# A gated recurrence on eight cores: reordering projections, z's products and an estimate's seeding within a step

**Trace summary.** How to read it: one execution, slowest core, us unless ns; L and a number is a source line. 1 busy time by engine, 2 the same in 40 slices (tenths; PEclk the granted TensorE clock), 3 DMA queues, 4 the chain that set the end, 5 groups by cost and what they waited for, 6 DMA issues and landing times.

```text
span 150.6 us, 7218 instructions; the slowest of 8 cores (148.2 to 150.6 us)
## 1 busy us (share of the span) xinstructions
PE 134.0 (89%) x2967; PEld 111.2 (74%) x2967; DVE 114.4 (76%) x680; ACT 75.8 (50%) x430; POOL 3.6 (2%) x7
## 2 busy tenths in 40 slices
PE   7759999999999888999899899999998899998982
PEld 2358998778887777788788778778787676776761
DVE  0545547888787888888788888888787878788873
ACT  3024456645555566554546566454545454545441
POOL 1007000000000000000000000000000000000000
PEclk9975589999999999999999999999999999999998
DMA  5997000000000020000000110000000200000100
GB/s 150 188 302 257 13 0 4 9 4 0 4 4 0 7 74 0 4 7 0 7 4 0 45 34 0 7 4 2 4 4 4 72 4 0 4 4 0 61 4 17
DMA packets 2913, 4.94 MB, mean 33 GB/s; under 512 B 704, under 2 KB 832, under 8 KB 2880
## 3 DMA queue, kind: packets, MB, share of 16 engines
q1 hardware_dynamic: 2880, 4.48, 9.9%
HBM read 3.43 MB, written 1.05 MB: 30 GB/s over the span
## 4 chain that ended last, share of the span: by engine, by line
PE 50%; DVE 24%; ACT 12%; issue 6%; DMA 5%; SPq 1%; DVEq 0%
PE pre L324 16%; PE pre L316 9%; PE pre L354 9%; PE r_ps L332 8%; DVE frames L627 6%; DVE rh_lo L627 6%; DVE rh L627 6%; ACT r_ps L524 5%; DMA c_raw<-c 5%; PE pre L365 3%; PE hh_ps L332 3%; ACT pre L474 3%; DVE q_guess L627 3%; DVE s L627 2%; PE hh_ps L373 1%
## 5 line engine op out<-in xcount | busy, mean ns | idle before, releaser
L324 PE MATMUL pre<-frames,u_hi 128*128 128x48 f16 x1008 | 61.4, 183 | 0.0
L324 PE MATMUL pre<-frames,u_lo 128*128 128x48 f16 x756 | 45.2, 183 | 0.0
L324 PEld LDWEIGHTS pre<-frames,u_hi 128*128 128x128 f16 x1008 | 43.2, 96 | 0.1
L324 PEld LDWEIGHTS pre<-frames,u_lo 128*128 128x128 f16 x756 | 32.4, 96 | 0.0
L544 ACT ACTIVATE hh_ps<-pre 128x32 f32<-128x32 f32 x64 | 11.6, 182 | 26.9 <-PE pre L316 24.8
L332 PE MATMUL r_ps<-frames,u_hi 128*128 128x48 f16 x248 | 16.6, 185 | 5.3 <-DVE frames L627 4.1
L332 PEld LDWEIGHTS r_ps<-frames,u_hi 128*128 128x128 f16 x248 | 10.5, 96 | 13.8 <-DVE frames L627 7.5
L524 ACT ACTIVATE r_ps<-pre 128x32 f32<-128x32 f32 x63 | 11.5, 182 | 17.9 <-PE pre L316 17.9
L316 PE MATMUL pre<-rh_lo,u_hi 128*128 128x16 f16 x252 | 16.3, 173 | 3.0 <-DVE rh_lo L627 2.8
L332 PE MATMUL hh_ps<-frames,u_hi 128*128 128x48 f16 x248 | 16.9, 186 | 2.3 <-DVE frames L627 0.2
L627 DVE SCALAR_TENSOR_TENSOR rh<-r_ps,h_all 128x32 f32<-128x32 f32 x63 | 12.0, 190 | 6.8 <-ACT r_ps L524 4.3
(11 more groups left out here) (60 smaller groups left out, 201.6 us busy)
## 6 DMA issues: line engine op xcount, KB each, us to landing
x_sb<-x_t SPq DMA_DIRECT2D x4, 256.0 KB, 8.4
u_raw<-u SPq DMA_DIRECT2D x3, 256.0 KB, 3.4
c_raw<-c SPq DMA_DIRECT2D x3, 256.0 KB, 7.2
w_raw<-w SPq DMA_DIRECT2D x3, 256.0 KB, 9.1
out<-y_sb SPq DMA_DIRECT2D x3, 256.0 KB, 2.3
out<-y_sb SPq DMA_DIRECT2D x1, 192.0 KB, 2.2
out<-y_sb SPq DMA_DIRECT2D x1, 48.0 KB, 1.5
small_sb<-small SPq DMA_DIRECT2D x1, 19.0 KB, 5.5
```

The lines of the kernel that those rows point to most:

```text
L324: mm = nc.tensor.matmul(out_wide, weights[:, g, k, m * P:(m + 1) * P], framed[name][:, k, part], start=False, stop=False, skip_group_check ...
```

**Starting point.**

| what | value |
|---|---|
| time, median of 3 runs | 152.11 us (152.11 to 152.75) |
| the profiled execution's own time | 152.5 us |
| span of the slowest core in it | 150.6 us |
| TensorE busy | 134.0 us (89%) |
| TensorE weight loads busy | 111.2 us (74%) |
| VectorE busy | 114.4 us (76%) |
| ScalarE busy | 75.8 us (50%) |
| granted TensorE clock, cores | 0.959 to 0.977 |
| starts of the sigmoid of r (L524) | 77.08, 79.04, 81.00, 83.09, 85.18, 87.14, 89.23 us |

**Reference program.**

```python
def step(h, xs):
    xzt, xrt, xht = xs
    z = sigmoid(xzt + h @ U_z + vz)
    r = sigmoid(xrt + h @ U_r + vr)
    hh = tanh(xht + r * h @ U + vh)
    h_new = (1.0 - z) * h + z * hh
    return (h_new, h_new)
# xz, xr, xh = seq @ W_z, seq @ W_r, seq @ W;  vz, vr, vh = video @ C + b
# 64 steps, E = D_IN = 256, 128 sequences; the result is x + the h of every step
```

**Change tried.** Per step, TensorE makes one projection product (instead of two) before it waits for `rh_lo`, and the rest behind u_hi times `rh_lo`. It makes z's four u_lo products behind r's low products instead of ahead of them. On ScalarE, the seeding copy of the hh estimate, made in every fourth step (t % 4 == 2), comes behind `r_guess` instead of ahead of it; the copy of step 0 stays.

```diff
@@ TensorE, for t in range(1, T - 1)
                 times_u_guess(t, H, "rh_hi").then_inc(hh_guess_summed, 1)
                 times_u_framed(t, H, u_hi, "rh_hi")
                 times_u_framed(t, H, u_lo, "rh_hi")
-                project(todo, products[:2])
+                project(todo, products[:1])
                 pe.wait_ge(rh_lo_ready, t)
                 times_u(t, H, u_hi, rh_lo, last=True).then_inc(hh_summed, 1)
-                project(todo, products[2:])
+                project(todo, products[1:])
                 if t > T - CHUNK:
...
                 times_u_framed(t + 1, R, u_hi, "h_hi")
                 times_u_framed(t + 1, R, u_lo, "h_hi")
                 times_u_framed(t + 1, Z, u_hi, "h_hi")
-                times_u_framed(t + 1, Z, u_lo, "h_hi")
                 pe.wait_ge(h_lo_ready, t + 1)
                 times_u(t + 1, R, u_hi, h_lo, last=True).then_inc(r_summed, 1)
+                times_u_framed(t + 1, Z, u_lo, "h_hi")
                 times_u_framed(t + 1, Z, u_hi, "h_lo").then_inc(z_summed, 1)
@@ ScalarE, for t in range(T)
                 nc.scalar.activation(hh, sums(t, H), ACT.Tanh, scale=back_h).then_inc(hh_ready, 1)
 
-                if t == 0 or t % GROUP == GROUP - 2 and t + GROUP < T:
+                if t == 0:
 
                     act.wait_ge(h_made, q_count(t))
-                    seed_guess((t + GROUP - 1) // GROUP, H)
-                if t == 0:
+                    seed_guess(0, H)
                     take_x_hi(1)
...
                     nc.scalar.activation(r_guess[:].rearrange("p m b -> p (m b)"), guess_sums(t + 1, R), ACT.Sigmoid,
                                          scale=back_r).then_inc(r_guess_ready, 1)
+                if t % GROUP == GROUP - 2 and t + GROUP < T:
+                    act.wait_ge(h_made, q_count(t))
+                    seed_guess(t // GROUP + 1, H)
```

**After the run.** Faster: a run takes 1.6% less time than it did.

The changed kernel takes 149.98 us (median, 149.62 to 150.39), the kernel before 152.37 us on the same chip: a ratio of 0.984 (95% interval 0.9819 to 0.9861), so a gain clear of the noise, but under 2%. The granted TensorE clock is 1.00 through the steps of both kernels, so the clock has no part in the difference.

The account below looks back on a forecast made before the run. The steps are serial, so the length of one step sets the end. Gains of 1.3, 0.9 and 0.4 us sum to 2.6 us; 2.2 us was taken, since several paths lie close, giving 149.9 us, between 148.7 and 151.6.

Parts of the forecast that it names:

- The term of the copy: Steps t % 4 == 3 with projections: moving the copy and one projection takes about 0.11 us off each of 12, 1.3 us.
- The term of z's products: Step before those: z's u_lo products hold r's low products by about 0.06 us, in 15 steps, 0.9 us.
- The term of the other seedings: Steps behind the other seedings: may give 0.4 us.
- The floor: Undisturbed step, 1.96 us: nothing to take, since r's low products wait for VectorE's h_lo, not for z's products.
- The way to a slower kernel: All 62 steps: z's sum 0.10 us later, estimates late by 0.05 us in undisturbed steps, 153.2 us; slower had chance 0.07.

**Why the prediction was right, and what it mis-sized.**

Steps are counted from one sigmoid of r to the next. A bank seeding is the copy of v into a PSUM bank on ScalarE, in three steps of each chunk but the last; the x copy is made once in the first two chunks. A quiet step has neither in it or in the two steps before it.

**The main cause.** The change removed no work. It shortened the steps that stood above a floor of 1.96 us, by taking away waits behind work that could as well come later: 62 steps went from 125.25 to 122.66 us, 2.59 us, while the device time fell by 2.39 us, from 152.37 to 149.98 us. With two projections put back ahead of u_hi times rh_lo the steps took 1.19 us more, with the seeding copy put back ahead of r's estimate 0.99 us more, with z's products put back 0.45 us more. The sum, 2.63 us, is near the gain, but the parts are not independent: in the steps t % 4 == 3 they add up to 1.22 us of a gain of 1.46 us, in the steps t % 4 == 2 to 1.15 us where the gain is 0.83 us. The copy moved alone brought 1.41 us.

**The time.** 149.9 us was forecast, between 148.7 and 151.6, and 149.98 us was measured. The terms added up to 2.6 us; the prediction counted on 2.2 us of them, off the 152.11 us known then. The steps gave 2.59 us and the device time 2.39 us, from a median before of 152.37 us. That the numbers are so close is partly luck: one term was right for another cause than the one named.

**The term of the copy was right in size, and its path in part.** The prediction said that the copy delays r's estimate by 0.14 us, that this reaches the next step's u_hi times rh_lo, and that the 12 steps t % 4 == 3 with projections lose 1.3 us by it and by a projection less. They went from 24.91 to 23.58 us, 1.33 us. The copy moved alone, with two projections still ahead, brought 1.24 of these 1.33 us, so the copy was the main cause there and the second projection the lesser part. The 0.14 us are those of a long step; in the quiet steps t % 4 == 2 the copy held r's estimate by 0.09 us (0.38 us behind the start of its products before, 0.29 us after). With the copy put back ahead, r's estimate started 0.17 us behind the start of the copy, although its products had been ready for some 0.08 us (it starts 0.30 us behind their start where nothing holds it). The Trainium skill, page "TensorE: Matmul & The Clock Gate", specification table, calls ScalarE's queue a strict FIFO. The trace agrees: the estimate, its products ready, started only behind a copy that it does not need.

What the prediction left out is a second path, through the hh estimate. With the copy put back and one projection ahead, u_hi times rh_lo started on time, 0.06 us behind rh_lo, and the steps t % 4 == 3 still took 2.03 us, as the hh estimate ended too late for q_guess. The three such steps of the last chunk, which have no projections, gave 0.13 us by it (2.01 to 1.97 us each): before the change q_guess started 0.14 us behind s there instead of 0.10 us.

**The term of z's products was mis-sized.** The prediction gave z's u_lo products 0.06 us in each of 15 steps t % 4 == 2, 0.9 us. Put back alone, they cost 0.03 us in 16 steps, 0.45 us. The step that failed is the size: the 0.06 us between the end of h_lo and the start of r's low products, read from one long step of the kernel before, was booked to z's products, but it is the hand-over from VectorE to TensorE, which takes 0.05 to 0.06 us where nothing stands in the way. In the kernel before, z's products held r's low products in the 11 quiet steps t % 4 == 2 alone, where the same stretch is 0.09 to 0.10 us. All steps t % 4 == 2 lost 0.83 us, near the 0.9 us of this term, but 0.55 us of it came in the five steps behind a bank seeding or x copy, and 0.54 us returned there with the second projection put back. For this term the near hit is luck.

**The term of the other seedings was right.** 0.4 us was forecast for the steps behind them. The six steps at or behind a bank seeding that no other term counts went from 12.86 to 12.50 us, 0.36 us. A bank seeding takes 0.58 us on ScalarE and delays r's estimate just as the moved copy did; it stayed where it was, and what helped was that one projection less stood between rh_hi and u_hi times rh_lo. With two projections put back, all 12 steps at and behind the bank seedings took 0.74 us more, and the two behind an x copy 0.15 us.

**The floor was right.** The prediction said that an undisturbed step had nothing to give, since r's low products wait for h_lo from VectorE. Quiet steps with t % 4 of 0 or 1 took 1.96 to 1.97 us before and after. With 30 of the 36 projections of a chunk left out they still took 1.96 to 1.97 us at the full granted clock, although the profile of the changed kernel shows TensorE 93% busy and 80% of its chain of waits on it. The Trainium skill, page "Perfetto Trace Analysis", section "Identifying the Most-Contended Engine", holds that busy time of matmuls is no good measure of how close TensorE is to its limit, and names weight-load time as a better one. This case agrees on the first: matmuls were busy for 93% of the span, weight loads for 75%, and the missing projections were worth nothing.

**The way to a slower kernel did not come about.** The prediction feared 0.05 us more in every step, since z's sum comes later and the estimates with it. The hh estimate did come later: 0.38 us behind the sigmoid of r instead of 0.34 us in an undisturbed step. But it ended at 75.97 us, 0.06 us before q_guess started at 76.03 us, in its place right behind s; in steps where q_guess does wait for it, 0.03 us is enough. So little slack is left. What stands above the floor now are the first step, 2.33 us, and steps behind bank seedings and x copies, 2.02 to 2.04 us each.

**What to carry to other kernels.**

In a serial loop on several engines, list the length of each step before the change: the shortest repeated length is the floor of the chain, and what moving side work can win is at most the sum of what the other steps stand above it. For each long step find the first instruction that is late, here an estimate held behind a copy on an in-order engine; then ask what a second reordering still adds, because two causes of the same lateness can't both be booked in full. Before a gap is booked to the work that lies in it, look how long the same gap is where no work lies in it. Where the chain of waits shows an engine as busy nearly throughout, take away some of its work before you believe that it sets the pace.

**What the runs showed that was not expected.**

Without the projections, which cost no step time in the changed kernel, the clock did not stay up. With 30 of the 36 of a chunk left out, TensorE was busy for 3.47 and then 3.46 of 4 us on one core, and the granted clock went from 1.00 to 0.50, from 2.4 to 1.2 GHz; steps there took 2.12 to 2.32 us instead of 1.96 us, and the kernel with less work took 153.5 us. The clock fell at least once on each of the eight cores. It fell anew on none of them in the last 16 steps, where the kernel has products of zeros in place of projections and nothing was left out. In the changed kernel with all projections the granted clock was 1.00 in each of the stretches read between 20 and 144 us. That is one run of one kernel; what keeps the clock up was not tried further.
